# A two-layer cross-attention block on eight cores: high keys spread by VectorE from PSUM, attention's tiles interleaved on TensorE, output bias added to the tokens by GpSimd, low parts moved off VectorE

## The chip, the cores and the metric

The kernel runs on the 8 cores of one Trainium2 chip. The metric is device microseconds of one execution, taken on the slowest core; lower is better. No core talks to another, so each runs its own chain, and the one that ends last sets the time.

## The reference

The input is 4 batches of 512 tokens by 128 features, with 32 context rows per batch. Cut to its steps:

```python
x = x + xattn0(layernorm(x), ctx)        # 16 heads of 8, 32 keys: softmax(QK/sqrt(8)) V, then Wo and bo
x = x + moe0(layernorm(x))               # 8 experts 128->128, softmax gate, top 2 renormalised, bias be
x = x + mix1(ctx, layernorm(x))          # rows shifted; 8 rows of a rate-4 convolution; context rows placed
x = x + moe1(layernorm(x))               # 8 experts, silu(x w1) * (x w3) -> w2, H = 176, top 2 gates
```

## The kernel before, in words

Each core owns 256 tokens as two tiles of 128, HEAD (0) and TAIL (1). `ORDER = (TAIL, HEAD)`, so TAIL goes first everywhere. All arithmetic is fp32 in effect. Where a product must be fast it is done as three passes of the 32-bit "round" type: an operand is split into a high part (rounded) and a low part (the rest), and `three_passes` multiplies high by high, low by high and high by low. A plain fp32 product is issued once in the program and shows as two matmul records in the profile.

Every engine has its own program, written out by hand in order, and engines meet at semaphores: `wait_ge(s, n)` holds everything that stands behind it on that engine.

- Front. SyncE issues the loads in a fixed order: tokens `x`, `qk_in` (Wq, Wk, transposed context, their biases), then, once `x` has landed, `vo_in`, the bias row `rows`, `ffn0_in`, w1, w3, w2 and the rest. TensorE first runs 14 matmuls on zeros (`keep_clock(bank[5], WAKE)`), then the key product, one more idle matmul (`STAY`), the two transposes of the normalised tiles, the two query products, the value products (a row of bias, then `Wv`).
- Attention. The 32 keys are spread over 16 heads by a mask into `K_all`, 128 x 512, as high and low parts, both made by GpSimd from `KT_hi` (ScalarE) and `KT_lo` (VectorE). `ps_max` gives the row maxima (VectorE, `negmax`), four chunks of scores follow (`scores`, `less_maxima`), ScalarE takes exponentials, `values` sums them, and VectorE divides (`rden`, `attn`).
- Output. For each tile: transpose `attn`, a matmul of ones by the bias `bo`, a matmul that adds the tokens, then `Wo`.
- First feed-forward. Weights are split into `ffn0_hi` by VectorE, and `ffn0_lo` by GpSimd (first 512 columns) and VectorE (last 528 columns).
- Mixing layer, with `keep_clock` calls as filler on TensorE where it waits for VectorE.
- Second feed-forward. `first(c)` makes chunk c of 11 (six passes), into three pairs of banks used in a ring; ScalarE takes `silu`, VectorE multiplies (`gated`, `hidden`), `second(c)` sums the chunks. The first four chunks in `SECOND` read low parts of `hidden` made by GpSimd. The router (`route(1)`) starts from two small products of `xc1T`.

Of the kernel before, what the change touches and what calls it, by code (L numbers as in the profile page):

```python
# [14 lines left out]
def block_program(nc, x_rows, qk_pack, bias_rows, vo_pack, ffn0_pack, be, conv_pack, ctx_rows, w13_pack, w2_pack, out):  # L15
    f32 = mybir.dt.float32
# [61 lines left out]
    with es:  # L78
# [6 lines left out]
        def flat(v):  # L85
# [26 lines left out]
        bv, bo, conv_b = [rows[:, D * i:D * i + D] for i in range(3)]  # L112
        bg = rows[:, 3 * D:3 * D + E]
        vo_in = sb("vo_in", [P, 3 * D])
        Wv, Wo, ctxT_heads = [vo_in[:, D * i:D * i + D] for i in range(3)]
# [96 lines left out]
        w1_first_hi, ffn0_rest_lo = sem("w1_first_hi"), sem("ffn0_rest_lo")  # L212
        negmaxT_zeroed, gateT_zeroed, convZ_zeroed = sem("negmaxT_zeroed"), sem("gateT_zeroed"), sem("convZ_zeroed")

        k_psum, KT_hi, KT_lo, K_all_ready, v_psum, V_ready = (sem(s) for s in (
            "k_psum", "KT_hi_s", "KT_lo_s", "K_all_ready", "v_psum", "V_ready"))
# [75 lines left out]
        def _(pool):  # L292
# [27 lines left out]

            pool.wait_ge(masks_ready, 1)
            pool.wait_ge(xn_ready[0], TILES)
            for part, ready in ((hi, KT_hi), (lo, KT_lo)):
                pool.wait_ge(ready, 1)
                pool.tensor_tensor(K_all[part][:, :, :],
                                   KT_p[part][:, :].bitcast(f32).unsqueeze(1).broadcast_to([P, H, NKEY]),
                                   head_mask[:, :].unsqueeze(2).broadcast_to([P, H, NKEY]), ALU.mult
                                   ).then_inc(K_all_ready, 1)
# [25 lines left out]
        def _(act):  # L354
# [20 lines left out]
            act.wait_ge(k_psum, 1)  # L375
            act.activation(KT_p[hi][:, :], ps_keys[:, 0:NKEY], ACT.Identity, bias=bk_col).then_inc(KT_hi, 1)
# [3 lines left out]
            for t in ORDER:  # L380
                act.wait_ge(q_psum, turn(t))
                act.activation(q_p[hi][:, cols(t)], ps_q[t][:, 0:P], ACT.Identity, bias=bq_col).then_inc(q_hi, 1)
# [56 lines left out]
        def _(dve):  # L439
# [253 lines left out]
        def _(pe):  # L693
# [18 lines left out]
            pe.wait_ge(ld_qk, 16)  # L712
            pe.matmul(ps_keys[:, 0:NKEY], Wk, ctxT, start=True, stop=True).then_inc(k_psum, 1)
            keep_clock(bank[5], STAY)

            pe.wait_ge(ident_ready, 1)
            for t in ORDER:
                pe.wait_ge(xn_ready[0], turn(t))
                pe.transpose(ps_x1T[t][:, 0:P], xn[0][:, t, :], ident).then_inc(x1T_psum, 1)
            for t in ORDER:  # L720
                pe.wait_ge(x1T_ready, turn(t))
                pe.matmul(ps_q[t][:, 0:P], Wq, x1T[:, cols(t)], start=True, stop=True).then_inc(q_psum, 1)  # L722
# [6 lines left out]
            pe.wait_ge(K_all_ready, 1)  # L729
# [6 lines left out]
            pe.wait_ge(K_all_ready, 2)  # L736
# [254 lines left out]
```

## Time and profile before

| what | value |
|---|---|
| time, median of 3 runs | 46.78 us (46.75 to 46.89) |
| profiled execution, its own time | 46.84 us |
| span of its slowest core (core 1) | 45.0 us; the eight cores 42.9 to 45.0 us |
| busy: TensorE matmul / weight load | 40.1 us (89%) / 36.0 us (80%) |
| busy: VectorE, ScalarE, GpSimd | 29.8, 20.0, 22.7 us |
| the chain that ended last | TensorE 78%, DMA of `qk_in` 9%, VectorE 2%, ScalarE 2% |
| `vo_in` load | 192 KB, 2.8 us from issue to landing |
| `ffn0_in` load | 520 KB, 6.6 us from issue to landing |

The span runs from the first to the last instruction of a core; 46.84 - 45.0 = 1.84 us of the time lie around it. The granted clock of TensorE reads 1.000 for every core and stretch of this profile, so which of its levels it ran at has to be read from how long matmuls of one shape take. Durations of matmuls include their latency, so two that follow each other overlap in the timeline; the distance between their starts is what a matmul costs in a dense stream.

### The profile page before, as it was taken

The page shows a single profiled execution, that of the slowest core. Times are in us where ns is not written, and L with a number is a line of the kernel's source. Part 1 is how long each engine was busy: PE and PEld are TensorE (multiplying, and loading weights), DVE is VectorE, ACT ScalarE, POOL GpSimd, SP SyncE. Part 2 cuts the span into 40 slices and gives each one's busy share as a digit, 9 for nine tenths or more (in the row PEclk, how much of TensorE's full clock was granted, in tenths as well). Part 3 has the DMA queues.
Part 4 walks back from the last instruction along what each step waited for, and adds up shares of the span by engine and source line. Part 5 has one row for each costly group of instructions (what it writes and reads, how often), then busy time and mean ns, then how long its engine had stood idle before and what let it go on. Part 6 is the DMA issues. An engine that isn't in the chain of part 4 may idle for free.

```text
span 45.0 us, 802 instructions; the slowest of 8 cores (42.9 to 45.0 us)
## 1 busy us (share of the span) xinstructions
PE 40.1 (89%) x263; PEld 36.0 (80%) x263; DVE 29.8 (66%) x113; ACT 20.0 (45%) x53; POOL 22.7 (50%) x32
## 2 busy tenths in 40 slices
PE   0999489999999998999999999999999999999600
PEld 0997459987998895886999898599999999999300
DVE  2967320679998467899968489799198889980000
ACT  3940054304550354747994100519965798300200
POOL 4708049900969906004999414690780389830000
DMA  0364878989999721000000000000000000000012
GB/s 0 90 166 64 162 107 280 328 264 330 295 315 291 284 79 35 0 0 7 0 0 0 0 0 0 0 0 7 0 0 15 0 0 0 0 0 0 0 46 70
DMA packets 1350, 3.64 MB, mean 81 GB/s; under 512 B 169, under 2 KB 706, under 8 KB 1346
## 3 DMA queue, kind: packets, MB, share of 16 engines
q1 hardware_dynamic: 1346, 3.59, 28.1%
q8 instruction: 2, 0.03, 0.3%
q14 instruction: 2, 0.02, 0.1%
HBM read 3.46 MB, written 0.13 MB: 80 GB/s over the span
## 4 chain that ended last, share of the span: by engine, by line
PE 78%; DMA 9%; DVE 2%; ACT 2%; issue 1%; SPq 1%
DMA qk_in<-qk_pack 9%; PE banks L697 8%; PE banks L701 8%; PE banks L698 7%; PE bank L912 5%; PE banks L840 4%; PE banks L765 4%; PE bank L697 4%; PE bank L698 3%; PE bank L701 3%; PE bank L722 3%; PE banks L864 2%; PE banks L803 2%; PE banks L732 2%; PE banks L707 2%; PE banks L792 2%
## 5 line engine op out<-in xcount | busy, mean ns | idle before, releaser
L309 POOL TENSOR_TENSOR w_lo<-w_in,w_hi 128x768 fp32r<-128x768 f32 (+1 forms) x5 | 8.5, 1715 | 4.9 <-DVE weight L524 3.1
L697 PE MATMUL banks<-x1T_hi,w_hi 128*128 128x256 f32 x22 | 6.4, 293 | 0.0
L305 POOL TENSOR_TENSOR rstd<-mean_var,minus_half 128x1 f32<-128x1 f32 (+1 forms) x7 | 4.0, 571 | 4.8 <-DVE mean_var L459 4.8
L701 PE MATMUL banks<-x1T_lo,w_hi 128*128 128x256 f32 x22 | 6.3, 285 | 0.0
L698 PE MATMUL banks<-x1T_hi,w_lo 128*128 128x256 f32 x22 | 6.2, 281 | 0.0
L707 PE MATMUL banks<-idle_operand 128*128 128x256 f32 x19 | 4.6, 408 | 1.2 <-DVE idle_operand L532 1.2
L350 POOL TENSOR_TENSOR hidden_lo<-hidden,hidden_hi 128x512 fp32r<-128x512 f32 x3 | 3.9, 1295 | 2.3 <-ACT hidden_hi L429 2.2
L707 PEld LDWEIGHTS banks<-idle_operand 128*128 128x128 f32 x19 | 3.9, 299 | 1.2 <-DVE idle_operand L532 1.2
L668 DVE TENSOR_TENSOR gated<-banks,silu_h 128x512 f32<-128x512 f32 (+1 forms) x6 | 3.9, 643 | 1.5 <-ACT silu_h L425 1.4
L425 ACT ACTIVATE silu_h<-banks 128x256 f32<-128x256 f32 x11 | 4.0, 381 | 1.3 <-PE banks L701 1.3
L701 PEld LDWEIGHTS banks<-x1T_lo,w_hi 128*128 128x128 f32 x22 | 4.2, 189 | 0.0
L697 PEld LDWEIGHTS banks<-x1T_hi,w_hi 128*128 128x128 f32 x22 | 4.2, 190 | 0.0
L698 PEld LDWEIGHTS banks<-x1T_hi,w_lo 128*128 128x128 f32 x22 | 4.1, 188 | 0.0
L675 DVE TENSOR_TENSOR hidden<-bank,gated 128x512 f32<-128x512 f32 (+1 forms) x6 | 3.8, 640 | 0.1
L356 ACT ACTIVATE w_hi<-w_in 128x640 fp32r<-128x640 f32 (+1 forms) x4 | 3.1, 778 | 0.0
L912 PE MATMUL bank<-hidden,w_in 128*128 128x256 f32 x10 | 2.5, 379 | 0.0
L309 POOL TENSOR_TENSOR ffn_lo<-ffn_in,ffn_hi 128x512 fp32r<-128x512 f32 x1 | 1.4, 1408 | 2.1 <-DVE ffn_hi L577 2.1
L454 DVE BATCH_NORM_STATS2 bn<-banks 128x6 f32<-128x128 f32 x4 | 1.2, 299 | 1.9 <-PE banks L792 1.0
L840 PE MATMUL banks<-weighted,diagonals 128*128 128x128 f32 x16 | 2.3, 275 | 0.0
L840 PEld LDWEIGHTS banks<-weighted,diagonals 128*128 128x128 f32 x16 | 2.1, 191 | 0.1
L436 ACT ACTIVATE yT<-bank 128x256 f32<-128x256 f32 x1 | 0.4, 383 | 3.8 <-PE bank L912 3.8
L765 PE MATMUL banks<-V_aug,probsT 128*128 128x36 f32 x16 | 1.9, 276 | 0.0
(186 smaller groups left out, 106.4 us busy)
## 6 DMA issues: line engine op xcount, KB each, us to landing
w_in<-w_pack SPq DMA_DIRECT2D x3, 704.0 KB, 11.3
ffn_in<-ffn_pack SPq DMA_DIRECT2D x1, 520.0 KB, 6.6
conv_w<-conv_pack SPq DMA_DIRECT2D x1, 256.0 KB, 12.2
vo_in<-vo_pack SPq DMA_DIRECT2D x1, 192.0 KB, 2.8
qk_in<-qk_pack SPq DMA_DIRECT2D x1, 160.0 KB, 3.9
x<-x_rows SPq DMA_DIRECT2D x1, 128.0 KB, 2.1
out<-yT SPq DMA_DIRECT2D x1, 128.0 KB, 1.8
rows<-bias_rows SPq DMA_DIRECT2D x1, 1.5 KB
```

The source lines that it names most:

```text
L305: pool.tensor_tensor(rstd[:, k, at], mean_var[:, k, at, 1], minus_half[:, at], ALU.pow).then_inc(rstd_ready[k], 1)
L309: pool.tensor_tensor(part[lo][:, at], whole[:, at], part[hi][:, at].bitcast(f32), ALU.subtract).then_inc(low_ready, 1)
L350: pool.tensor_tensor(hidden_p[lo][:, PAIRS[n], :], hidden[:, PAIRS[n], :], hidden_p[hi][:, PAIRS[n], :].bitcast(f32), ALU.subtract).then_i ...
L425: act.activation(silu_h[:, c, :], h_bank(c, 0), ACT.Silu).then_inc(silu_ready, 1)
L668: dve.tensor_tensor(gated[:, PAIRS[n], :], h_banks(PAIRS[n], 1), silu_h[:, PAIRS[n], :], ALU.mult).then_inc(gated_ready, 1)
L675: dve.tensor_tensor(hidden[:, PAIRS[n], :], ps_gate[:, 0:S].unsqueeze(1).broadcast_to([P, width, S]), gated[:, PAIRS[n], :], ALU.mult).the ...
L697: pe.matmul(o, lhs[hi], rhs[hi], start=start, stop=False)
L698: pe.matmul(o, lhs[lo], rhs[hi], start=False, stop=False)
L701: return pe.matmul(o, lhs[hi], rhs[lo], start=False, stop=stop)
L707: pe.matmul(free_bank[:, 0:S], idle_operand[:, 0:P], idle_operand[:, :], start=True, stop=True)
L840: last = pe.matmul(ps_mix[t][:, 0:D], ident, weighted[:, t, e - DVE_E, :], start=(e == DVE_E), stop=(e == E - 1))
L912: pe.matmul(ps_y[:, 0:S], w2_in[:, P * c:P * c + P], hidden[:, c, :], start=False, stop=(c == SECOND[-1])).then_inc(y_psum, 1)
```

## The change

It has seven edits.

1. The high part of the spread keys, `K_all[hi]`, is made by one VectorE instruction straight from the key product in PSUM (add bias, multiply by the head mask), 128 x 512. `KT_hi` moves from ScalarE to VectorE behind it, `KT_lo` behind that. GpSimd makes only `K_all[lo]`.
2. On TensorE the key product stands between the two transposes, no longer ahead of both, and the idle matmul stands behind them.
3. The bias `bo` comes in as 128 equal rows in `vo_in` (256 KB in place of 192), and GpSimd adds it to the tokens once (`x_bo`); the output needs one matmul for tokens and bias where it had two.
4. The output of the two tiles is interleaved: transpose TAIL, start TAIL, transpose HEAD, finish TAIL, start HEAD, finish HEAD.
5. The last 528 columns of `ffn0_lo` move from VectorE to GpSimd. GpSimd's low part of w1 goes behind `deviation(1)`.
6. In the mixing layer, four idle matmuls ahead of the context product go, and two come behind the second inputs.
7. The router's products of the second feed-forward move behind chunk 0 of `first`, and ScalarE makes `x1T_hi` ahead of `xc1T`.

```diff
-            for part, ready in ((hi, KT_hi), (lo, KT_lo)):
-                pool.wait_ge(ready, 1)
-                pool.tensor_tensor(K_all[part][:, :, :],
...
+            pool.wait_ge(KT_lo, 1)
+            pool.tensor_tensor(K_all[lo][:, :, :], KT_p[lo][:, :].bitcast(f32).unsqueeze(1).broadcast_to([P, H, NKEY]),
+                               head_mask[:, :].unsqueeze(2).broadcast_to([P, H, NKEY]), ALU.mult).then_inc(K_all_lo, 1)
+            pool.wait_ge(ld_x, 16)
+            pool.wait_ge(ld_vo, 16)
+            pool.tensor_tensor(x_bo[:, :, :], x[:, :, :], bo_rows.unsqueeze(1).broadcast_to([P, TILES, D]), ALU.add
...
-            low_part(ffn0_p, ffn0_in, PIECES0[0], ffn0_hi, ffn0_lo)
+            for n, at in enumerate(PIECES0):
+                low_part(ffn0_p, ffn0_in, at, ffn0_hi, ffn0_lo, n + 1)
...
+            deviation(1)
             low_part(w1_p, w13_in[:, 0, :], PIECES[0], w1_first_hi, w1_lo)
-            deviation(1)
...
+            x_high(1)
             act.wait_ge(xcT_psum, TILES)
             act.activation(xc1T[:, :], ps_xcT[:, 0:S], ACT.Copy).then_inc(xcT_ready, 1)
-            x_high(1)
...
+            dve.scalar_tensor_tensor(K_all[hi][:, :, :], ps_keys[:, 0:NKEY].unsqueeze(1).broadcast_to([P, H, NKEY]), bk_col,
+                                     head_mask[:, :].unsqueeze(2).broadcast_to([P, H, NKEY]), ALU.add, ALU.mult
+                                     ).then_inc(K_all_hi, 1)
+            dve.tensor_scalar(KT_p[hi][:, :], ps_keys[:, 0:NKEY], bk_col, None, ALU.add).then_inc(KT_hi, 1)
...
-            dve.wait_ge(ffn0_hi, 2)
-            dve.tensor_tensor(ffn0_p[lo][:, PIECES0[1]], ffn0_in[:, PIECES0[1]], ffn0_p[hi][:, PIECES0[1]].bitcast(f32), ALU.subtract
-                              ).then_inc(ffn0_rest_lo, 1)
...
+            attention_transposed(TAIL)
+            start_output(TAIL)
+            attention_transposed(HEAD)
+            attention_output(TAIL)
+            start_output(HEAD)
+            attention_output(HEAD)
...
-            keep_clock(bank[3], 4)
...
+            keep_clock(bank[0], 2)
...
             for c in range(NCH):
                 first(c)
                 if c == 0:
+                    route_logits()
                     residual(HEAD)
```

TensorE in the front, before: behind the 14 idle matmuls stand the key product (`banks<-qk_in`), an idle matmul and the transposes of the normalised tiles (`diagonals,xn`).

```order
L707 MATMUL banks<-idle_operand 128x256 x13
L713 MATMUL banks<-qk_in 128x32 [waits ld_qk]
L707 MATMUL banks<-idle_operand 128x256
L719 MATMUL banks<-diagonals,xn 128x128 [waits xn_ready0,ident_ready]
L719 MATMUL banks<-diagonals,xn 128x128 [waits xn_ready0]
L722 MATMUL bank<-x1T,qk_in 128x128 [waits x1T_ready] x2
```

And with the change:

```order
L714 MATMUL banks<-idle_operand 128x256 x13
L723 MATMUL banks<-diagonals,xn 128x128 [waits xn_ready0,ident_ready]
L726 MATMUL banks<-qk_in 128x32 [waits ld_qk]
L723 MATMUL banks<-diagonals,xn 128x128 [waits xn_ready0]
L714 MATMUL banks<-idle_operand 128x256
L730 MATMUL bank<-x1T,qk_in 128x128 [waits x1T_ready] x2
```

The transpose of TAIL stands now ahead of the wait for the load `ld_qk`, which held both transposes.

VectorE in the front, before: behind the normalised tiles stand the low keys, the low queries, the maxima, and later the split of the first feed-forward's weights, with its low part ahead of the attention's division (`rden`).

```order
L470 TENSOR_SCALAR xn<-x,mean_var,rstd 128x128 [waits rstd_ready0] x2
L559 SCALAR_TENSOR_TENSOR KT_lo<-banks,qk_in,KT_hi 128x32 [waits KT_hi_s]
L563 SCALAR_TENSOR_TENSOR q_lo<-bank,qk_in,q_hi 128x128 [waits q_hi_s] x2
L568 TENSOR_REDUCE negmax<-banks 128x16 [waits max_psum] x2
L571 TENSOR_TENSOR V_aug<-banks,key_head_mask 128x16x8 [waits v_psum]
L577 CAST ffn_hi<-ffn_in 128x512 [waits ld_ffn0]
L577 CAST ffn_hi<-ffn_in 128x528
L579 TENSOR_TENSOR ffn_lo<-ffn_in,ffn_hi 128x528 [waits ffn0_hi_s]
L581 MEMSET gate0T 128x256
L586 RECIPROCAL rden<-banks 128x16 [waits pv_psum]
```

And with the change:

```order
L472 TENSOR_SCALAR xn<-x,mean_var,rstd 128x128 [waits rstd_ready0] x2
L563 SCALAR_TENSOR_TENSOR K_all_hi<-banks,qk_in,head_mask 128x512 [waits masks_ready,ld_qk,k_psum]
L566 TENSOR_SCALAR KT_hi<-banks,qk_in 128x32
L568 SCALAR_TENSOR_TENSOR KT_lo<-banks,qk_in,KT_hi 128x32 [waits KT_hi_s]
L572 SCALAR_TENSOR_TENSOR q_lo<-bank,qk_in,q_hi 128x128 [waits q_hi_s] x2
L577 TENSOR_REDUCE negmax<-banks 128x16 [waits max_psum] x2
L580 TENSOR_TENSOR V_aug<-banks,key_head_mask 128x16x8 [waits v_psum]
L586 CAST ffn_hi<-ffn_in 128x512 [waits ld_ffn0]
L586 CAST ffn_hi<-ffn_in 128x528
L588 MEMSET gate0T 128x256
L593 RECIPROCAL rden<-banks 128x16 [waits pv_psum]
```

Two instructions came in ahead of the low keys, one of them 128 x 512, and the 128 x 528 low part ahead of `rden` is gone.

TensorE at the start of the second feed-forward, before: the router's products (`ffn_in,xc1T`) stand between the last transposes and chunk 0.

```order
L803 MATMUL banks<-diagonals,xn 128x128 [waits xn_ready3] x2
L885 MATMUL banks<-ffn_in,xc1T 128x8 [waits xcT_ready]
L885 MATMUL banks<-ffn_in,xc1T 128x8
L697 MATMUL banks<-x1T_hi,w_hi 128x256 [waits w1_lo_s,xT_hi_s1]
L698 MATMUL banks<-x1T_hi,w_lo 128x256
L701 MATMUL banks<-x1T_lo,w_hi 128x256 [waits xT_lo_s1]
L697 MATMUL banks<-x1T_hi,w_hi 128x256 [waits w3_lo_s]
L698 MATMUL banks<-x1T_hi,w_lo 128x256
L701 MATMUL banks<-x1T_lo,w_hi 128x256
L875 MATMUL bank<-diagonals,x 128x128 [waits x3_ready]
```

And with the change:

```order
L813 MATMUL banks<-diagonals,xn 128x128 [waits xn_ready3] x2
L704 MATMUL banks<-x1T_hi,w_hi 128x256 [waits w1_lo_s,xT_hi_s1]
L705 MATMUL banks<-x1T_hi,w_lo 128x256
L708 MATMUL banks<-x1T_lo,w_hi 128x256 [waits xT_lo_s1]
L704 MATMUL banks<-x1T_hi,w_hi 128x256 [waits w3_lo_s]
L705 MATMUL banks<-x1T_hi,w_lo 128x256
L708 MATMUL banks<-x1T_lo,w_hi 128x256
L896 MATMUL banks<-ffn_in,xc1T 128x8 [waits xcT_ready]
L896 MATMUL banks<-ffn_in,xc1T 128x8
L885 MATMUL bank<-diagonals,x 128x128 [waits x3_ready]
```

The router's products stand behind the six passes of chunk 0.

## Rows read from the trace of the kernel before

**Rows 1.** Spans of the cores: microseconds from first to last instruction, granted clock.
```profile
...
core 1: 45.0 us, clock 1.000
core 2: 43.9 us, clock 1.000
...
```

**Rows 2.** Timeline, TensorE, core 1, front: start, duration, instructions.
```profile
...
5.15 0.64 PE L713 MATMUL banks<-qk_in 128*128 128x32 f32 x2 [0.61 <-DMA qk_in<-qk_pack]
...
5.96 0.63 PE L719 MATMUL banks<-diagonals,xn 128*128 128x128 f32 x2
6.74 1.22 PE L722 MATMUL bank<-x1T,qk_in 128*128 128x128 f32 x4 [0.15 <-ACT x1T L379]
...
8.47 1.20 PE L732 MATMUL banks<-K_all_hi,q_hi 128*128 128x512 f32 x2
9.47 0.41 PE L697 MATMUL bank<-q_hi,K_all_hi 128*128 128x256 f32 x1
...
```

**Rows 3.** Timelines, VectorE, ScalarE, GpSimd, core 1, front.
```profile
...
4.12 0.35 DVE L470 TENSOR_SCALAR xn<-x,mean_var,rstd 128x128 f32<-128x128 f32 x1 [0.29 <-POOL rstd L305]
...
9.28 1.29 DVE L568 TENSOR_REDUCE negmax<-banks 128x16 f32<-128x512 f32 x2 [0.53 <-PE banks L732]
...
5.83 0.29 ACT L376 ACTIVATE KT_hi<-banks,qk_in 128x32 fp32r<-128x32 f32 x1 [3.08 <-PE banks L713]
...
7.29 1.04 POOL L325 TENSOR_TENSOR K_all_lo<-KT_lo,head_mask 128x512 fp32r<-128x512 f32 x1
...
```

**Rows 4.** Timelines, TensorE and VectorE, core 2, attention.
```profile
...
6.54 0.71 PE L732 MATMUL banks<-K_all_hi,q_hi 128*128 128x512 f32 x2
...
10.03 1.90 PE L765 MATMUL banks<-V_aug,probsT 128*128 128x36 f32 x16
13.05 0.33 PE L785 MATMUL bank<-diagonals,attn 128*128 128x128 f32 x1 [1.12 <-DVE attn L588]
...
10.63 1.66 DVE L579 TENSOR_TENSOR ffn_lo<-ffn_in,ffn_hi 128x528 fp32r<-128x528 f32 x1
...
```

**Rows 5.** Timeline, TensorE, core 3, front.
```profile
...
6.78 0.40 PE L725 MATMUL banks<-rows,ones 128*128 128x128 f32 x2
...
```

**Rows 6.** Timelines, VectorE and TensorE, core 1, attention's output.
```profile
...
14.48 0.29 DVE L588 TENSOR_TENSOR attn<-banks,rden 128x128 f32<-128x128 f32 x1
...
14.16 0.33 PE L785 MATMUL bank<-diagonals,attn 128*128 128x128 f32 x1
...
14.86 0.49 PE L792 MATMUL banks<-vo_in,aT 128*128 128x128 f32 x2
...
15.82 0.49 PE L792 MATMUL banks<-vo_in,aT 128*128 128x128 f32 x2
...
```

**Rows 7.** Timelines, VectorE and TensorE, core 1, around the token mix's input.
```profile
...
24.76 0.35 DVE L470 TENSOR_SCALAR xn<-x,mean_var,rstd 128x128 f32<-128x128 f32 x1
...
23.83 0.72 PE L707 MATMUL banks<-idle_operand 128*128 128x256 f32 x4
...
25.37 0.23 PE L860 MATMUL banks<-diagonals,xn 16*128 16x16 f32 x1
...
```

**Rows 8.** Timelines of four engines, core 1, second feed-forward.
```profile
...
29.21 0.58 DVE L476 TENSOR_TENSOR x1T_lo<-banks,x1T_hi 128x128 fp32r<-128x128 f32 x2 [0.24 <-ACT x1T_hi L361]
...
29.06 0.61 PE L885 MATMUL banks<-ffn_in,xc1T 128*128 128x8 f32 x4
...
29.86 0.37 PE L701 MATMUL banks<-x1T_lo,w_hi 128*128 128x256 f32 x1
...
38.65 0.28 PE L697 MATMUL bank<-hidden_hi,w_hi 128*128 128x256 f32 x1
...
32.00 1.35 ACT L425 ACTIVATE silu_h<-banks 128x256 f32<-128x256 f32 x4
...
37.05 2.70 POOL L350 TENSOR_TENSOR hidden_lo<-hidden,hidden_hi 128x512 fp32r<-128x512 f32 x2 [0.17 <-ACT hidden_hi L429]
...
```

More of the change, by code:

```diff
@@ L111, in block_program @@
         rows = sb("rows", [P, bias_rows.shape[1]])
[L112 to L115, printed above, removed]
+        bv, conv_b = [rows[:, D * i:D * i + D] for i in range(2)]
+        bg = rows[:, 2 * D:2 * D + E]
+        vo_in = sb("vo_in", [P, 4 * D])
+        Wv, Wo, ctxT_heads, bo_rows = [vo_in[:, D * i:D * i + D] for i in range(4)]
+        x_bo = sb("x_bo", [P, TILES, D])
         ffn0_in = sb("ffn0_in", [P, W0])
@@ L211, in block_program @@
         idle_ready, eps_ready = sem("idle_ready"), sem("eps_ready")
-        w1_first_hi, ffn0_rest_lo = sem("w1_first_hi"), sem("ffn0_rest_lo")
+        w1_first_hi, x_bo_ready = sem("w1_first_hi"), sem("x_bo_ready")
         negmaxT_zeroed, gateT_zeroed, convZ_zeroed = sem("negmaxT_zeroed"), sem("gateT_zeroed"), sem("convZ_zeroed")
-        k_psum, KT_hi, KT_lo, K_all_ready, v_psum, V_ready = (sem(s) for s in (
-            "k_psum", "KT_hi_s", "KT_lo_s", "K_all_ready", "v_psum", "V_ready"))
+        k_psum, KT_hi, KT_lo, K_all_hi, K_all_lo, v_psum, V_ready = (sem(s) for s in (
+            "k_psum", "KT_hi_s", "KT_lo_s", "K_all_hi_s", "K_all_lo_s", "v_psum", "V_ready"))
         x1T_psum, x1T_ready, q_psum, q_hi, q_lo, max_psum, negmax_ready, e_psum, probs_ready, pv_psum, attn_ready = (
@@ L719, in _ @@
                 pe.transpose(ps_x1T[t][:, 0:P], xn[0][:, t, :], ident).then_inc(x1T_psum, 1)
+                if turn(t) == 1:
+                    pe.wait_ge(ld_qk, 16)
+                    pe.matmul(ps_keys[:, 0:NKEY], Wk, ctxT, start=True, stop=True).then_inc(k_psum, 1)
+            keep_clock(bank[5], STAY)
             for t in ORDER:
@@ L774, in _ @@
                 values(c, t)
-            def start_output(t):
-                pe.matmul(ps_o[t][:, 0:D], ones[:, :], bo, start=True, stop=False)
-            def add_tokens(t):
-                pe.matmul(ps_o[t][:, 0:D], ident, x[:, t, :], start=False, stop=False)
+            pe.wait_ge(x_bo_ready, 1)
             def attention_transposed(t):
@@ L785, in attention_transposed, with start_output, attention_output @@
                 pe.transpose(ps_aT[t][:, 0:P], flat(attn[:, t, :, :]), ident).then_inc(aT_psum, 1)
-            for t in ORDER:
-                attention_transposed(t)
-                start_output(t)
-                add_tokens(t)
+            def start_output(t):
+                pe.matmul(ps_o[t][:, 0:D], ident, x_bo[:, t, :], start=True, stop=False)
+            def attention_output(t):
                 pe.wait_ge(aT_ready, turn(t))
                 pe.matmul(ps_o[t][:, 0:D], aT[:, t, :], Wo, start=False, stop=True).then_inc(o_psum, 1)
+            attention_transposed(TAIL)
[4 more added lines that the diff above has]
+            attention_output(HEAD)
             pe.matmul(ps_bg[:, 0:E], ones[:, :], bg, start=True, stop=True).then_inc(bg_psum, 1)
-            pe.wait_ge(ffn0_lo, 1)
-            pe.wait_ge(ffn0_rest_lo, 1)
             keep_clock(bank[7], 5)
+            pe.wait_ge(ffn0_lo, len(PIECES0))
             def transposed(k, rows_of, ready):
@@ L881, in _, with route_logits @@
             transposed(1, xn[NORM[1]], xn_ready[NORM[1]])
-            pe.wait_ge(xcT_ready, 1)
-            for t in ORDER:
-                last = pe.matmul(ps_logits[1][:, E * t:E * t + E], xc1T[:, cols(t)], ffn0_in[:, XW + E:XW + 2 * E],
-                                 start=(turn(t) == 1), stop=(turn(t) == TILES))
-            last.then_inc(logit_psum[1], 1)
+            def route_logits():
+                pe.wait_ge(xcT_ready, 1)
+                for t in ORDER:
+                    last = pe.matmul(ps_logits[1][:, E * t:E * t + E], xc1T[:, cols(t)], ffn0_in[:, XW + E:XW + 2 * E],
+                                     start=(turn(t) == 1), stop=(turn(t) == TILES))
+                last.then_inc(logit_psum[1], 1)
             def first(c):
@@ L960 @@
     shared = {
-        "bias_rows": np.concatenate([a[f"L0_xattn_{n}"] for n in ("bv", "bo")] + [a["L1_xattn_conv_b"], a["L0_ffn_bg"]])[None],
+        "bias_rows": np.concatenate([a["L0_xattn_bv"], a["L1_xattn_conv_b"], a["L0_ffn_bg"]])[None],
         "ffn0_pack": join(by_row(a["L0_ffn_We"]), a["L0_ffn_Wg"], a["L1_ffn_w_router"].T),
```

22 lines of the change are left out of this document (10 added, 12 removed).

## The prediction

> **What bounds the kernel now.** I read the spans of the cores first. Core 1 ends last with 45.0 us, core 2 has 43.9 [rows 1], and the eight reach from 42.9 up. The program is the same on all, so the first question is where core 1 loses over a microsecond. The chain that ended last is TensorE's for 78% and the `qk_in` load for 9%, so I followed TensorE's timeline on core 1 and set the others beside it.
>
> Core 1's `qk_in` lands late. TensorE has stood idle 0.61 us when the key product starts at 5.15, and both transposes stand behind it (5.96), then the queries (6.74) [rows 2]. It also runs at the lower of its two levels (1.2 and 2.4 GHz) for a long time. The granted clock reads 1.000 and does not show it; the matmuls do. A 128 x 256 pass takes 0.41 us at 9.47 [rows 2], and 0.28 at 38.65 [rows 8]. Core 3 had no such gap, and its two bias passes at 6.78 take 0.40 us together [rows 5], the higher level. So core 1 pays twice: the late load, and three microseconds more at half rate. Its maxima product starts at 8.47 [rows 2], core 2's at 6.54 [rows 4].
>
> The other cores have another brake. On core 2 `values` ends at 10.03 + 1.90 = 11.93, but `attn` is transposed only at 13.05, after 1.12 us of idling for VectorE, which was busy until 12.29 with the low part of the first weights (10.63 + 1.66) [rows 4]. On core 1 that wait does not exist: the transpose starts at 14.16 as TensorE comes free [rows 6]. From there both have the same left: 45.0 - 14.16 = 30.84 us, 43.9 - 13.05 = 30.85 [rows 1, 4, 6]. The kernel is thus the front of its worst core plus one common rest.
>
> **The sum for core 1, front.** The transpose of TAIL needs only its tile, ready at 4.12 + 0.35 = 4.47 [rows 3], so it starts as the idle matmuls end, near 4.57, and is copied out before the load lands. The key product still starts at 5.15. The transpose of HEAD follows near 5.6, the idle matmul near 5.75, and the query product of TAIL near 5.96, where the first transpose was. That is 0.78 us earlier than 6.74 [rows 2]. Behind it stand two queries and two value products.
>
> The keys: ScalarE read the product at 5.83, and GpSimd then spread the low part from 7.29 to 8.33 [rows 3]. Now VectorE reads at 5.83. A 128 x 512 multiply-add from PSUM is not in the trace. Its nearest row is the maximum over 128 x 512 from PSUM, two in 1.29 [rows 3], so 0.65 to 0.75; I take 0.75. Then `KT_hi` 0.2 and `KT_lo` 0.25, and GpSimd's 1.04 from 7.1, so the low keys come near 8.15 where they came at 8.33. The high keys come near 6.6, long before their product. A price at either end moves this by 0.1 us.
>
> If the clock stays low as before, the maxima product starts near 7.68 in place of 8.47, and the rest of attention is 0.75 earlier, since the high level comes in at the same moment and a little less work is left for it.
>
> If it rises as on core 3, near 6.8, the last two front products and all scores run at the high level. The maxima product then starts near 7.26, 0.72 later than core 2's 6.54, and core 2's own stretch from there to the end of `values` follows [rows 4]: 11.93 + 0.72 = 12.65. That is 14.16 - 12.65 = **1.51 us** earlier. I take this case. The transpose now fills half of the idle 0.61 us, and the queries no longer wait for a copy, so TensorE stands without work for about 0.3 us ahead of 6.8 where it stood 0.61 + 0.15 us [rows 2]; core 3 stood about 0.15 and had risen.
>
> **Attention's division.** VectorE's 1.66 us go to GpSimd [rows 4]. For core 2 that returns the 1.1 us of waiting, for core 1 nothing as it stands; with its earlier `values` the cover would have gone, so the edit is what lets the 1.51 through. GpSimd's two low parts, each nearer 1.66 than 1.04 us [rows 3, 4], lie between 11 and 14.2, and TensorE wants them near 15; cover 0.9 us. `x_bo` (256 columns, about half of 1.04) [rows 3] and 64 KB more of `vo_in` (0.2 us on later loads) are covered on GpSimd and VectorE by their waits for `ffn0_in`.
>
> A row and a page differ here. On VectorE 528 columns took 1.66 us [rows 4] while GpSimd did a like part of 512 beside it. The Trainium skill, GPSIMD Engine Reference, section Engine selection, calls GpSimd about twice as slow for two-input elementwise work; an estimate by it, 3.3 us for the moved part, would end near 16 and cost TensorE up to 1 us; the row of VectorE's 1.66 does not bear out that it is the faster engine here. The same page's Specifications say that the two engines share SBUF interfaces when VectorE has two SBUF inputs, which would explain VectorE's slow row.
>
> **Output.** HEAD's `attn` is ready at 14.48 + 0.29 = 14.77 [rows 6]. Before, its transpose waited for the whole of TAIL's output; the last product started at 15.82. Now it runs near 14.82 with 0.29 to its end, the copy of 0.28 follows, and the last product starts near 15.50. Gain **0.33 us**, between 0.2 (if TAIL's product, now behind the transpose, is late for VectorE) and 0.5.
>
> **Mixing layer.** Four idle matmuls from 23.83 go, two come. The first product of the normalised tile stood at 25.37 although its input was ready at 24.76 + 0.35 = 25.11 [rows 7]. The bound is 25.15; **0.22 to 0.26 us** gained, I take 0.26.
>
> **Second feed-forward.** Here the change costs. Chunk 0's third pass at 29.86 waits for `x1T_lo`, made by 29.21 + 0.58 = 29.79. The router's four passes from 29.06 (ends 29.67) filled that wait, so they were free [rows 8]. Behind chunk 0 they lie in a full stream: four passes at 0.11 us, **0.44 us**. ScalarE's new order gains nothing, because `x1T_hi` of HEAD was bound by its transpose. And the logits come 1.36 us later (31.03 for 29.67), with them the exponentials, the load of the silu table and the first silu (33.36 for 32.00) [rows 8]. From there I replayed VectorE, ScalarE and GpSimd by their durations. The banks of chunk 0 come free near 34.8, TensorE wants them at 35.0. The second low part of `hidden`, done at 37.05 + 1.35 = 38.40 before, comes near 39.35, and TensorE wants it at 38.65 + 0.44 = 39.09 [rows 8]: a new stall of **0.29 us**. Together +0.73, between 0.44 (no stall) and 1.1 (each link 0.1 later, and a wait at the banks too).
>
> **Sum.** -1.51 - 0.33 - 0.26 + 0.73 = -1.37 us. Against the profiled execution's 46.84, 0.06 over the median, that is 45.47; I say 45.5.
>
> **Rivals.**
> - The clock of the worst core still rises only near 10. For it: 0.3 us of idling stays before the key product. Against: core 3. Then -0.75 - 0.33 - 0.26 + 0.73 = -0.61, 46.2 us. Chance 0.27.
> - The load lands on time on all cores, or the worst core is one like core 2. Then 43.9 - 1.05 + 0.14 = 43.0, with 1.84 around it 44.8 us. For it: seven of eight cores are so. Against: the runs' three times lie within 0.14 us, so the worst core is bad each time. Chance 0.1.
> - Slower: the clock of one core rises later than before, since the idle matmul and the queries come at other moments. Attention after 10 is some 4 us; at half rate it costs about 1.8 more, 46.2 + 1.8 = 48 us. It decides from a rise later than about 11.2, where half rate has eaten the 0.61. Nothing in eight cores shows so late a rise. Chance 0.05.
> - The moved low part takes twice its 1.66 us on GpSimd. It then ends near 15.9 where TensorE wants it near 15: +0.5 to 1, 46.2 us. GpSimd's 1.04 us for 512 columns [rows 3] speaks against it. Chance 0.05. It is the case of the page's rule above.
> - The gain is eaten: low clock and a second feed-forward at its bad end, 46.84 - 0.61 + 0.37 = 46.6. Chance 0.05.
>
> My forecast holds 0.48. The range runs from 44.9 to 46.4 us. A difference of 0.3% (0.14 us) is about what can be told from none. Faster 0.89, same 0.04, slower 0.07.
>
> **What would show it.** On the worst core: the transpose of TAIL ahead of the key product, the queries near 6.0, matmuls of 0.28 us before 8; `attn` transposed near 12.7, with no wait for VectorE on any core; HEAD's last output product 0.7 us behind TAIL's; the first transposed token product 0.26 us nearer; the first silu 3.5 us behind the third pass of chunk 0 where it was 2.14 (less than 2.8 and my last part is wrong), and an idle gap at the third chunk of the last products. Passes of 0.41 us after 9 would make it 46.2.

## The result, and the profile after

The changed kernel took 46.12 us, the median of 4 executions (45.39, 45.53, 46.72, 46.75), and the kernel before 46.84 (46.75 to 46.92). The ratio of 0.9706 (0.9662 to 0.975, faster) compares the two executions near 45.4 us with the four of before, since executions more than 1.5% over a kernel's fastest, or with a whole die at a lower clock, are left out of ratios here and below. Over all four the medians differ by 0.72 us, or 1.5%, and two of the four gained next to nothing. A median of 46.12 describes none of the four, and the spans of the cores say why. In the profiled execution, of 46.72 us, seven cores lie at 43.0 to 43.5 us and one at 44.9:

```profile
...
core 3: 44.9 us, clock 0.999
...
core 7: 43.2 us, clock 1.000
...
```

In the two executions of 45.39 and 45.53 us no core is above 43.7. In the other one of 46.75 core 5 has 44.9.

TensorE on core 3, front. Columns are start, duration, engine and line, operation, and in brackets the idle time before it and what ended it; this answers [rows 2]:

```profile
...
4.70 0.44 PE L723 MATMUL banks<-diagonals,xn 128*128 128x128 f32 x1 [0.15 <-DVE xn L472]
5.13 0.64 PE L726 MATMUL banks<-qk_in 128*128 128x32 f32 x2
5.58 0.45 PE L723 MATMUL banks<-diagonals,xn 128*128 128x128 f32 x1
...
6.04 1.15 PE L730 MATMUL bank<-x1T,qk_in 128*128 128x128 f32 x4
...
7.70 1.20 PE L740 MATMUL banks<-K_all_hi,q_hi 128*128 128x512 f32 x2
...
10.26 0.54 PE L704 MATMUL banks<-q_hi,K_all_hi 128*128 128x256 f32 x1
10.62 0.30 PE L705 MATMUL banks<-q_hi,K_all_lo 128*128 128x256 f32 x1
...
```

The order works as written. TAIL's transpose is ahead of the key product, the queries start at 6.04 in place of 6.74, and no gap above 0.15 us is left before them. Yet each pass still takes 0.41 us, and the level rises only inside the passes of 10.26 to 10.62 (0.54, then 0.30), later than on core 1 before, where the last slow pass of the scores started at 9.68. Core 7, in the same execution, already had the high level:

```profile
...
6.42 0.75 PE L740 MATMUL banks<-K_all_hi,q_hi 128*128 128x512 f32 x2
7.56 0.38 PE L704 MATMUL bank<-q_hi,K_all_hi 128*128 128x256 f32 x1 [0.39 <-POOL K_all_lo L325]
...
```

VectorE, GpSimd and TensorE on core 3 around attention's end, to set beside [rows 3, 4, 6]:

```profile
...
5.80 0.75 DVE L563 SCALAR_TENSOR_TENSOR K_all_hi<-banks,qk_in,head_mask 128x512 fp32r<-128x512 f32 x1 [0.72 <-PE banks L726]
...
14.19 0.29 DVE L595 TENSOR_TENSOR attn<-banks,rden 128x128 f32<-128x128 f32 x1
...
7.17 1.04 POOL L325 TENSOR_TENSOR K_all_lo<-KT_lo,head_mask 128x512 fp32r<-128x512 f32 x1 [2.48 <-DVE KT_lo L568]
...
10.41 2.67 POOL L310 TENSOR_TENSOR ffn_lo<-ffn_in,ffn_hi 128x512 fp32r<-128x512 f32 x2 [0.74 <-DVE ffn_hi L586]
...
13.96 0.30 PE L789 MATMUL bank<-diagonals,attn 128*128 128x128 f32 x1
...
14.70 0.41 PE L796 MATMUL banks<-vo_in,aT 128*128 128x128 f32 x2
...
15.23 0.49 PE L796 MATMUL banks<-vo_in,aT 128*128 128x128 f32 x2
...
```

The spread of the high keys took 0.75 us. Both low parts are GpSimd's now, two in 2.67. `attn` is transposed with no wait, at 13.96 for 14.16 before. The last product of the output starts 1.27 behind the first transpose, for 1.66 before, and 0.53 behind TAIL's, where I had said 0.7.

TensorE and ScalarE on core 3 from the mixing layer on, to set beside [rows 7, 8]:

```profile
...
24.20 0.48 PE L714 MATMUL banks<-idle_operand 128*128 128x256 f32 x2
24.62 0.23 PE L870 MATMUL banks<-diagonals,xn 16*128 16x16 f32 x1
...
28.76 0.39 PE L704 MATMUL banks<-x1T_hi,w_hi 128*128 128x256 f32 x1 [0.37 <-ACT x1T_hi L364]
...
29.11 0.37 PE L708 MATMUL banks<-x1T_lo,w_hi 128*128 128x256 f32 x1
...
29.67 0.51 PE L896 MATMUL banks<-ffn_in,xc1T 128*128 128x8 f32 x4
...
38.47 0.36 PE L704 MATMUL bank<-hidden_hi,w_hi 128*128 128x256 f32 x1
...
32.44 1.49 ACT L427 ACTIVATE silu_h<-banks 128x256 f32<-128x256 f32 x5
...
```

The first normalised product starts 10.66 behind the first transpose of `attn` (before 25.37 - 14.16 = 11.21), chunk 0 starts 14.80 behind it (before 15.37), and the last product ends 13.54 behind chunk 0's first pass (before 12.88). That is -0.57 and +0.66, so the common rest is +0.09 us. What made executions of 45.4 us possible is ahead of all that.

### The profile page after: what moved, and what is told of

Read it like the earlier page. It is cut to its first block, busy times and chain, and to the rows that moved or that the text cites. A ratio compares the mean times of both kernels' runs of the same rounds, so it can differ in the third digit from the quotient of the medians.

```text
span 44.9 us, 796 instructions; the slowest of 8 cores (43.0 to 44.9 us)
## 1 busy us (share of the span) xinstructions
PE 40.2 (90%) x257; PEld 35.9 (80%) x257; DVE 28.8 (64%) x114; ACT 19.7 (44%) x52; POOL 23.5 (52%) x33
## 4 chain that ended last, share of the span: by engine, by line
PE 79%; DVE 6%; DMA 5%; issue 2%; ACT 1%; POOL 1%
PE banks L704 8%; PE banks L708 8%; PE banks L705 7%; PE bank L923 5%; DMA x<-x_rows 5%; PE bank L704 4%; PE banks L850 4%; PE banks L773 4%; PE bank L705 4%; PE bank L708 4%; PE banks L874 2%; PE bank L730 2%; PE banks L813 2%; PE banks L740 2%; PE banks L723 2%
## 5 line engine op out<-in xcount | busy, mean ns | idle before, releaser
L310 POOL TENSOR_TENSOR ffn_lo<-ffn_in,ffn_hi 128x512 fp32r<-128x512 f32 (+1 forms) x2 | 2.7, 1356 | 0.7 <-DVE ffn_hi L586 0.7
L325 POOL TENSOR_TENSOR K_all_lo<-KT_lo,head_mask 128x512 fp32r<-128x512 f32 x1 | 1.0, 1045 | 2.5 <-DVE KT_lo L568 2.5
L431 ACT ACTIVATE hidden_hi<-hidden 128x512 fp32r<-128x512 f32 x3 | 1.9, 633 | 0.5 <-DVE hidden L682 0.4
```

The costliest lines, as they stand in the source:

```text
L310: pool.tensor_tensor(part[lo][:, at], whole[:, at], part[hi][:, at].bitcast(f32), ALU.subtract).then_inc(low_ready, 1)
```

## The experiments

Every kernel was timed with the kernel before on the same chip; on these chips that one took 46.92 to 47.37 us (medians of 11). The experiments stand in groups of four: the first four ran on one chip, the next four on a second, the last four on a third. Since the spans of the cores are listed for each execution, I also count in how many one core has kept the lower level or lost the high one: a span over 44.3 us, or over 43.7 where edit 7 is undone and the rest is 0.6 shorter. I call it a bad core. By that count the kernel before had one in 32 of 33 executions; the one without took 45.65 us, only 0.1 to 0.3 over the changed kernel's good ones. The count mixes causes, which the mean granted clock of a core tells apart in part: core 3 above, slow in the front only, reads 0.999, and such cores in the profiles below read 0.995 or more; the cores that are seen to lose the high level behind a wait read 0.927 to 0.964.

**Edit 2 alone.** The kernel before with the key product between the transposes:

```diff
+                if turn(t) == 1:
+                    pe.wait_ge(ld_qk, 16)
+                    pe.matmul(ps_keys[:, 0:NKEY], Wk, ctxT, start=True, stop=True).then_inc(k_psum, 1)
```

> The kernel before with edit 2 alone: the key product stands between the two transposes, the idle matmul behind them, and ScalarE copies TAIL's transpose ahead of KT_hi. My theory: the time is set by whether one core keeps the lower clock level until about 10 us, and this order makes that rarer. Then executions fall in two groups, about 46.5 us where a core keeps it (span 44.7) and about 45.8 where none does (worst core like core 2 before, 43.9, which still waits for VectorE). Rival, the level is incidental and the gain comes from the shorter output, mixing layer and division: 46.7 to 46.8 in every execution.

Measured: 47.79 us, no better than the kernel before beside it (47.37, single executions from 46.72 to 51.56), and no theory had that. On its worst core (47.2 us) the front was quick. Its VectorE and TensorE:

```profile
...
12.20 0.77 DVE L578 CAST ffn_hi<-ffn_in 128x512 fp32r<-128x512 f32 x2 [2.62 <-DMA ffn_in<-ffn_pack]
13.00 1.65 DVE L580 TENSOR_TENSOR ffn_lo<-ffn_in,ffn_hi 128x528 fp32r<-128x528 f32 x1
...
15.42 0.47 PE L787 MATMUL bank<-diagonals,attn 128*128 128x128 f32 x1 [2.41 <-DVE attn L589]
15.69 0.63 PE L780 MATMUL banks<-rows,ones 128*128 128x128 f32 x2
...
```

The same core in stretches of 1 us. Columns are the stretch and its length, busy time and count of TensorE, its weight loads, VectorE, ScalarE and GpSimd, then the granted clock, DMA share and GB/s:

```profile
...
14.00:15.00 1.00, 0.00 (x0) 0.00 (x0) 1.00 (x3) 0.00 (x0) 0.97 (x2) 0.91 0.87 297
15.00:16.00 1.00, 0.58 (x3) 0.58 (x4) 0.79 (x4) 0.07 (x1) 0.92 (x2) 0.50 0.94 384
16.00:17.00 1.00, 1.00 (x7) 1.00 (x7) 0.00 (x0) 0.21 (x1) 1.00 (x1) 0.50 0.57 225
17.00:18.00 1.00, 1.00 (x6) 1.00 (x5) 0.50 (x2) 0.58 (x2) 0.22 (x1) 0.50 0.21 78
18.00:19.00 1.00, 1.00 (x10) 1.00 (x9) 0.44 (x2) 0.33 (x1) 0.00 (x0) 0.88 0.08 16
...
```

`ffn0_in` was late by 2.62 us, VectorE's low part of 1.65 stood ahead of the division, and TensorE waited 2.41. Then its granted clock was 0.50 until past 18 us; `rows,ones` took 0.63 for 0.39. So there is a second way to a bad core, which I had counted only as a wait: the low part on VectorE costs the wait and the half rate behind it. On core 5 a wait of 0.67 was followed by the same level, while core 2 before waited 1.12 [rows 4] and kept the high one, so the length of the wait doesn't decide it by itself. Core 2 of this profile, too, waited 1.34 and read 1.000.

**More idle matmuls at the start.** The kernel before with three more:

```diff
-    WAKE, STAY = 14, 1
+    WAKE, STAY = 17, 1
```

> The kernel before with 17 idle matmuls at the start in place of 14, so that TensorE works until about 5.3 us and the late load of qk_in leaves no gap. Theory: no core keeps the lower level beyond about 7 us, so no 128 x 256 pass of 0.41 us after 8 on any core; the worst core is one like core 2, up to 0.4 later at the front, 45.7 to 46.2 us in every execution. Rival, the level does not hang on the gap: the idle matmuls only push the key product back, 46.8 to 47.3 us.

Measured: 47.49 us, ratio 1.0102 (1.0006 to 1.0199): no gain, and whether there is a small loss stays unclear. No core in its profile had passes of 0.41 us after 8 us. The worst (45.7 us) waited 1.40 for VectorE, and had half rate behind that:

```profile
...
13.88 0.33 PE L785 MATMUL bank<-diagonals,attn 128*128 128x128 f32 x1 [1.40 <-DVE attn L588]
...
```

and in stretches:

```profile
...
17.00:18.00 1.00, 1.00 (x6) 1.00 (x6) 0.64 (x4) 0.00 (x0) 0.70 (x1) 0.50 0.15 53
...
```

**The gap filled.** The changed kernel, with two idle matmuls between TAIL's transpose and the wait for `qk_in`:

```diff
                 if turn(t) == 1:
+                    keep_clock(bank[5], 2)
                     pe.wait_ge(ld_qk, 16)
```

> The changed kernel with two more idle matmuls between TAIL's transpose and the wait for qk_in, which fill what is left of the gap. Theory: no core keeps the lower level, all executions lie together at 45.4 to 45.7 us, spans within 0.6 us of each other. Rival, how the front is filled does not decide it: two groups as with the change, 45.6 and 46.9 us, both later by the two idle matmuls where the load is early.

Measured: 45.94 us, ratio 0.977 (0.9697 to 0.9844); five executions within 45.76 to 46.26, and no core of its profile with a slow front. (The sixth took 49.65; the four cores of one die read 0.845 to 0.896.) The two groups are gone, for a price of about 0.4 us over the good executions of the changed kernel, which was not timed beside it.

**Edit 7 undone.** The changed kernel with the router's products ahead of chunk 0:

```diff
-                if c == 0:
-                    route_logits()
```

> The changed kernel with edit 7 undone: the router's products ahead of chunk 0 again, xc1T ahead of x1T_hi. Theory: the four passes were free in TensorE's wait for x1T_lo and cost 0.44 us behind chunk 0, with 0.1 to 0.2 us of stall at the third chunk of the last products. So 0.6 us less than the changed kernel: 44.8 us where no core keeps the lower level, 46.1 where one does; from chunk 0's first pass to the last product 12.9 us in place of 13.5. Rival, the new order hides as much as it costs (x1T_hi is made earlier): within 0.15 us of the changed kernel, 45.3 to 45.5.

Measured: 45.69 us, ratio 0.9532 (0.9421 to 0.9642). Its two executions without a bad core took 44.82 and 44.83, against 45.39 and 45.53: 0.6 us. In the profiled one core 6 kept the lower level until 10.07 and had 44.0. Its chunk 0 and its last products:

```profile
...
28.57 0.36 PE L704 MATMUL banks<-x1T_hi,w_hi 128*128 128x256 f32 x1
...
39.92 1.46 PE L922 MATMUL bank<-hidden,w_in 128*128 128x256 f32 x6
```

From the first pass to the end that is 12.81 us, where core 3 of the changed kernel needed 13.54: 0.73 us.

**Edit 5 alone.** The kernel before with the last 528 columns of the low part on GpSimd:

```diff
-            dve.tensor_tensor(ffn0_p[lo][:, PIECES0[1]], ffn0_in[:, PIECES0[1]], ffn0_p[hi][:, PIECES0[1]].bitcast(f32), ALU.subtract
-                              ).then_inc(ffn0_rest_lo, 1)
```

> The kernel before with edit 5 alone: both low parts of the first feed-forward's weights on GpSimd. My theory now has two causes of a bad core: at the front TensorE keeps its lower level until about 10 us (a), and where ffn0_in lands late VectorE's low part of 1.66 us holds the attention's division, TensorE stands 1.4 to 2.4 us and falls to its lower level (b). This edit takes away (b) only: no core with a granted clock near 0.962 and no wait for attn over 0.5 us; worst core about 44.9 by (a), 46.6 to 46.8 us. Rival, the low part costs only its own wait: one core in ten keeps a clock of 0.962 as before.

Measured: 46.45 us. No core of its profile waited at `attn`. Two had the slow front (44.8 and 45.2 us, with waits of 0.42 and 0.41 for `qk_in`), while core 3 waited 0.60 and had the high level by its maxima product. One execution without a bad core took 45.45, what the whole change gives in such a one.

**Edit 5 undone.** The changed kernel with that part back on VectorE:

```diff
-            for n, at in enumerate(PIECES0):
-                low_part(ffn0_p, ffn0_in, at, ffn0_hi, ffn0_lo, n + 1)
+            low_part(ffn0_p, ffn0_in, PIECES0[0], ffn0_hi, ffn0_lo)
```

> The changed kernel with edit 5 undone: the second low part is VectorE's again, ahead of the division. Theory: (b) comes back. Where ffn0_in lands after 9.8, TensorE waits 1 to 2.4 us for attn, some cores show a clock of 0.962 and spans of 45 and more, and the time is 46.3 to 47.5 us. Rival, the front (a) is all that matters: within 0.3 us of the changed kernel, 45.4 to 45.7 where no core keeps the lower level.

Measured: 46.18 us, ratio 0.9778 (0.9655 to 0.9901), by its median no different from the changed kernel. But the waits are back, 0.32, 0.58 and 1.21 us on three cores of the profiled execution, and behind the last of them the half rate, in a core of 46.7 us (core 7, 44.7 us, had the slow front):

```profile
...
13.39 0.30 PE L790 MATMUL bank<-diagonals,attn 128*128 128x128 f32 x1 [1.21 <-DVE attn L596]
...
```

and in stretches:

```profile
...
15.00:16.00 1.00, 1.00 (x7) 1.00 (x7) 0.96 (x6) 0.06 (x1) 0.24 (x1) 0.57 0.76 284
...
17.00:18.00 1.00, 1.00 (x6) 1.00 (x6) 0.71 (x4) 0.73 (x1) 1.00 (x1) 0.50 0.07 16
...
```

**Edit 1 undone.** The changed kernel with GpSimd spreading both parts of the keys, from ScalarE's `KT_hi`:

```diff
-            dve.scalar_tensor_tensor(K_all[hi][:, :, :], ps_keys[:, 0:NKEY].unsqueeze(1).broadcast_to([P, H, NKEY]), bk_col,
+            for part, ready, made in ((hi, KT_hi, K_all_hi), (lo, KT_lo, K_all_lo)):
```

> The changed kernel with edit 1 undone: KT_hi on ScalarE behind TAIL's copy, both spread keys on GpSimd. Theory: VectorE's two instructions delay KT_lo by 0.9 us but GpSimd had 1.04 us of the high keys ahead of it, so scores start within 0.2 us of the changed kernel; the maxima product now waits for GpSimd (high keys at about 6.5), up to 0.3 later. 0 to 0.3 us slower. Rival, the spread on VectorE holds the low keys back: 0.1 to 0.3 us faster.

Measured: 45.67 us, ratio 0.9768 (0.9673 to 0.9864). Its good executions took 45.36 to 45.48, the changed kernel's 45.39 and 45.53. The edit is worth nothing that can be measured so, with the two kernels not timed side by side.

**Router first, one idle matmul in the gap.** Edit 7 undone, and:

```diff
                 if turn(t) == 1:
+                    keep_clock(bank[5], 1)
```

> The changed kernel with edit 7 undone and one idle matmul between TAIL's transpose and the wait for qk_in. Theory: 0.6 us from the router as measured, and cores that keep the lower level at the front become rare for 0.1 to 0.2 us on all cores: 44.9 to 45.1 us in nearly every execution, spans all within 0.8 us. Rival, one idle matmul is too little: one core in 30 keeps it, and such executions take 45.7.

Measured: 45.71 us (45.58 to 45.80), one group, but not a good one: the slowest core had 43.8 to 44.0 in each execution. In the profile that was core 2, which still waited 0.16 for `qk_in` and had the lower level until 9.69. But that holds for the profile alone. In the other five executions the slowest core reads 0.955 to 0.960, which a slow front alone doesn't give (core 2 read 1.000). Cores 4 and 5 of the profile, 43.4 us each, read 0.958 and 0.959 with a quick front; they lost clock at the end, as the last section shows. So this kernel had a third kind of bad core, and only 2 of its 6 executions had a core over the bound that reads 0.99 or more. It doesn't show that one idle matmul is too little.

**Router first, two idle matmuls.** This one joins what had helped:

```diff
-                    keep_clock(bank[5], 1)
+                    keep_clock(bank[5], 2)
```

> The changed kernel with edit 7 undone and two idle matmuls between the transpose of TAIL and the wait for qk_in. If the two kinds of bad core are the whole story, every execution should lie together: no core with passes of 0.41 us after 9 us, attn transposed on all cores between 12.1 and 13.0 without a wait, all spans up to 43.3, time 45.1 to 45.4 us (44.8 of the undisturbed executions with edit 7 undone, plus up to 0.4 for the two idle matmuls). If the held level comes at random whatever TensorE does, one execution in two has a core near 44 to 44.8 and the times split between 44.9 and 46.2.

Measured: **45.08 us** (45.03 to 45.18, six executions), and no core above 43.4 in any of them. TensorE on core 3:

```profile
...
4.74 0.77 PE L714 MATMUL banks<-idle_operand 128*128 128x256 f32 x2
5.32 0.43 PE L727 MATMUL banks<-qk_in 128*128 128x32 f32 x2
...
7.34 0.72 PE L741 MATMUL banks<-K_all_hi,q_hi 128*128 128x512 f32 x2
...
```

It beats both kernels: 1.04 us under the changed kernel's median of 46.12 (not timed beside it), and 1.95 under the 47.03 that the kernel before took beside it, with a bad core in 10 of 11 executions. The 0.63 us under the run with one idle matmul can't be put down to the second one: here no core read below 0.99 in any execution, on another chip, and there the slowest did in five of six.

**The output tile by tile.** The same, with edit 4 undone:

```diff
-            attention_transposed(TAIL)
-            start_output(TAIL)
-            attention_transposed(HEAD)
...
+            for t in ORDER:
+                attention_transposed(t)
+                start_output(t)
+                attention_output(t)
```

> The same, with edit 4 undone as well: transpose, tokens and Wo of TAIL, then of HEAD. The prediction's term for the output says 0.33 us more than the run beside it (0.2 to 0.5): 45.4 to 45.7 us, with the last product of the output starting about 1.0 us behind the first one instead of 0.55. Rival: the later work waits for VectorE's layer norm of TAIL, not for HEAD's output, and the interleaving gains nothing, under 0.1 us.

Measured: 45.39 us; the four executions without a bad core 45.27 to 45.45, their middle 45.31, so 0.23 us over the run beside it. Of the other two, 46.21 had a core of 44.4 us that read 1.000, and 47.57 one of 45.8 that read 0.925, though VectorE has no low part here. The first transpose and the last product on core 0, this kernel first, then the one with edit 4:

```profile
...
12.82 0.30 PE L790 MATMUL bank<-diagonals,attn 128*128 128x128 f32 x1
...
14.45 0.49 PE L797 MATMUL banks<-vo_in,aT 128*128 128x128 f32 x2
...
```

```profile
...
12.79 0.30 PE L790 MATMUL bank<-diagonals,attn 128*128 128x128 f32 x1
...
14.07 0.49 PE L797 MATMUL banks<-vo_in,aT 128*128 128x128 f32 x2
...
```

1.63 and 1.28 us: 0.35 on the path, of which 0.23 reaches the end.

**Edit 5 and seventeen idle matmuls.** The kernel before with both and nothing else:

```diff
-    WAKE, STAY = 14, 1
+    WAKE, STAY = 17, 1
...
-            low_part(ffn0_p, ffn0_in, PIECES0[0], ffn0_hi, ffn0_lo)
+            for n, at in enumerate(PIECES0):
+                low_part(ffn0_p, ffn0_in, at, ffn0_hi, ffn0_lo, n + 1)
```

> The kernel before with edit 5 alone and three more idle matmuls at the start (17), nothing else of the change. If the time of before is set by the two kinds of bad core and the rest of the change sums to near nothing (-0.57 for output and mixing, +0.66 for the second feed-forward), both gone gives 45.4 to 45.9 us in nearly all executions, 1 us under before, with no core above 43.9. If either edit needs the others, it stays between 46.2 and 46.8.

Measured: 46.63 us, a miss. Two executions took 45.62 and 45.65, as expected with both kinds of bad core gone. But four had one core of 44.8 to 45.1, although the key product doesn't wait. They read 0.994 to 0.998, as cores with a slow front do, but the profiled execution was a good one, so which mechanism they had wasn't seen.

**Edit 2 undone.** The changed kernel with the key product first:

```diff
+            pe.wait_ge(ld_qk, 16)
+            pe.matmul(ps_keys[:, 0:NKEY], Wk, ctxT, start=True, stop=True).then_inc(k_psum, 1)
+            keep_clock(bank[5], STAY)
             pe.wait_ge(ident_ready, 1)
```

> The changed kernel with edit 2 undone: the key product and its wait for qk_in stand ahead of both transposes again. By the theory that the idle time ahead of the key product keeps TensorE at the lower level, more executions have a core with passes of 0.41 us near 10 us, and the median rises from 46.1 to 46.7, with single executions at 45.5. By the rival that edit 2 has no part in it, the times split as the changed kernel's did, with a median of 45.5 to 46.3.

Measured: 46.84 us against 47.03 of the kernel before beside it, nearly all of the gain gone; five of six executions had a bad core, and each reads 0.997 or 1.000. Cores 5 and 3 of its profile, key product and maxima:

```profile
...
5.14 0.64 PE L721 MATMUL banks<-qk_in 128*128 128x32 f32 x2 [0.60 <-DMA qk_in<-qk_pack]
...
8.46 0.77 PE L739 MATMUL banks<-K_all_hi,q_hi 128*128 128x512 f32 x1
...
```

```profile
...
5.42 0.41 PE L721 MATMUL banks<-qk_in 128*128 128x32 f32 x2 [0.88 <-DMA qk_in<-qk_pack]
...
7.54 0.71 PE L739 MATMUL banks<-K_all_hi,q_hi 128*128 128x512 f32 x2
...
```

Core 5 is core 1 of before again [rows 2]. Core 3 waited longer, 0.88 us, and still got the high level. So the length of the gap doesn't fix it for a core: core 3 of the changed kernel had the slow front with no gap above 0.15.

Executions with a bad core, by what stands ahead of the key product (without edit 2 alone and the three idle matmuls alone, which have VectorE's low part and a bad core in all 13). The last column counts only those in which a core over the bound reads 0.99 or more, as with a slow front:

| TensorE ahead of the key product | kernels | with a bad core | with one that reads 0.99 or more |
|---|---|---|---|
| load awaited before both transposes | edits 5 alone, 5 with 17 idle, 2 undone | 14 of 18 | 14 of 18 |
| TAIL's transpose, nothing or one idle matmul | the change, edits 7, 5 or 1 undone, router first with one | 17 of 28 | 9 of 28 |
| TAIL's transpose and two idle matmuls | the gap filled, router first with two, output by tile | 4 of 18 | 2 of 18 |

The step from the first row to the others, where edit 2 comes in, also shows in the last column on single chips: 5 of 6 (edit 5 alone) against 4 of 18 (edit 5 undone, edit 1 undone, router first with one) on the second, 5 of 6 (edit 2 undone) against 1 of 12 (router first with two, output by tile) on the third. Those kernels differ in other edits as well. The step from the second row to the third, 9 of 28 to 2 of 18, is a hint and no more: the rows differ in their chips, and the bound is a choice.

Edits 3 and 6 were never undone by themselves; edit 3's part in the shorter output and edit 6's in the mixing layer are read from timelines alone.

## Why the prediction was right, and where not

I had said 45.5 us, range 44.9 to 46.4. The median of 46.12 is inside the range, but by luck: it is the middle of two groups, two executions without a bad core, which took what I forecast (45.39, 45.53), and two with one (46.72, 46.75), which lie above my range. That it comes near my first rival (46.2) says nothing for that rival, since no execution took that. Step by step:

- **The kernel as front of its worst core plus a common rest** holds: 30.84 us before, 30.94 after. But "worst core" meant to me core 1 of one profile. It is a draw over eight cores in every execution, and I should have asked how often each kind of bad core comes. The three close times before meant that nearly every execution draws one, not that the worst core is one fixed case. My choice of 45.5 over 46.2 rested on core 3 of before, one core in one execution.
- **The front, -1.51** is the step that failed. The order gave what I said (queries at 6.04 for my 5.96, the maxima at 7.70 for 7.68 at the low level). The level did not follow on core 3: it rose near 10.5 and the front gained 0.20. Even my lower case, -0.75, assumed that the rise stays at its moment; it came some 0.5 later, so what was gained ahead of it was mostly lost behind it. The slower rival had that mechanism, at a larger size. On the other cores of that execution the maxima start at 6.42 to 6.78 with the high level, and `attn` is transposed at 12.11 to 12.59, near the 12.65 of the case I took.
- **The keys** took 0.75, as estimated from the maximum's row, but undoing the edit cost nothing that could be measured.
- **Attention's division.** The wait is gone on every core of the profile, as said. GpSimd's two parts took 2.67 together, 1.34 each, where VectorE took 1.65 to 1.66 for 528 columns. A nearer row than the 1.04 us that I used stood in the trace of before, GpSimd's own part of 512 columns on core 2, beside VectorE's of 1.66:

```profile
...
10.33 1.39 POOL L309 TENSOR_TENSOR ffn_lo<-ffn_in,ffn_hi 128x512 fp32r<-128x512 f32 x1 [2.20 <-DVE ffn_hi L577]
...
```

By that the rule of the Trainium skill (GPSIMD Engine Reference, Engine selection), that GpSimd is about twice as slow for two inputs, is not borne out in this place; an estimate by it, 3.3 us, was 2 us too long, and its rival is out. No row here has this instruction on VectorE with GpSimd idle throughout, so what each engine does to the other stays open. What I missed is the worth of the edit: the wait of up to 2.4 us is followed by half rate on that core, in spans of 45.7 to 47.2 us.
- **Output, -0.33**: -0.39 on core 3's timeline, 0.35 in the pair above, 0.23 at the end. **Mixing, -0.26**: both terms together were -0.55 to the first normalised product, so it got about 0.16.
- **Second feed-forward, +0.73**: measured +0.66 against the kernel before, and +0.73 against the changed kernel with edit 7 undone. The router's four passes cost 0.36 for my 0.44, the first silu is 3.33 behind the third pass for my 3.5, and the stall at the third chunk is 0.12 (38.47, where 38.35 would be without) for my 0.29. Without its last edit the change would be faster by 0.6 to 0.7 us where no core is bad.

So -0.33 - 0.26 + 0.73 = +0.14 against +0.09 measured, and the gain is in how often a core has a bad front or a late division. That edit 2 and edit 5 each bear on this is shown (46.84 us without edit 2; waits and half rate back without edit 5). For edit 5 the link is not one to one: waits of 1.12 and 1.34 us left the high level alone, and with the edit in place single cores still read 0.962 (edit 7 undone, the execution of 46.40 us) and 0.925 (output by tile, 47.57), of which no trace was kept. What decides the level in the front stays open. The length of the wait doesn't by itself, and with three more idle matmuls at the start, beside edit 5, 4 of 6 executions still had a core that reads like a slow front.

## What to carry to other kernels

When eight equal cores are timed by the slowest, read which kinds of bad core there are and how often each comes, from the spans and the granted clocks of several executions, before costing a change on one of them; two kernels with the same count of bad cores can have them for different reasons. Work that is hidden on TensorE (the router's products in a wait) becomes a cost when it moves into a full stream, however early its result was. Read a wait of TensorE by the duration of the matmuls behind it too, and try work or one or two idle matmuls in a wait for a load: with two, 2 of 18 executions had a core that reads like a slow front, with one or none 9 of 28.

## What the runs showed of the hardware

The rise to the high level in the front comes at one of two times. In the 14 profiles of this case, 8 cores each, 104 cores start their last matmuls of lower-level duration by 6.8 us, and 8 cores between 8.3 and 10.3 us; none lies between. A core that misses the first time loses over a microsecond (`attn` transposed at 13.96 us on core 3 of the changed kernel, at 12.11 to 12.59 on the others). So what stands ahead of the key product can change how often a core misses it, as the counts above suggest; it doesn't move the rise along with the gap, as my forecast had it.

In the router-first kernel with one idle matmul, core 4 lost some clock at the end, in a stream of matmuls without a gap:

```profile
...
25.00:30.00 5.00, 4.97 (x37) 4.42 (x38) 3.65 (x21) 2.82 (x7) 2.83 (x3) 1.00 0.01 2
30.00:35.00 5.00, 5.00 (x43) 5.00 (x43) 4.32 (x7) 3.62 (x10) 2.84 (x3) 0.95 0.01 3
35.00:42.00 7.00, 5.88 (x35) 5.08 (x33) 2.88 (x6) 1.57 (x4) 2.14 (x2) 0.81 0.00 0
...
```

```profile
...
33.45 0.28 PE L705 MATMUL banks<-x1T_hi,w_lo 128*128 128x256 f32 x1
...
34.34 0.30 PE L708 MATMUL banks<-x1T_lo,w_hi 128*128 128x256 f32 x1
34.48 0.30 PE L704 MATMUL banks<-x1T_hi,w_hi 128*128 128x256 f32 x1
...
```

Passes took 0.30 us for 0.28, and stood 0.13 apart for 0.12, with a granted clock of 0.81 that is neither of the two levels. Half rate would have put them 0.21 apart, as 8.70 and 8.91 us were on core 3 of the changed kernel. The Trainium skill (TensorE: Matmul & The Clock Gate, section Seeing it yourself) describes a third state beside the two levels, in which a peak-current limit takes a whole die to 13/16 of the full clock. The level agrees, as 13/16 is 0.8125; the whole die doesn't in this profile, where cores 4 and 5 read 0.81 from 35 us on and cores 6 and 7 of the same die 1.00. In three other executions of this kernel all four cores of that die read 0.957 to 0.960 over the whole span. From the first transpose of `attn` to the end core 4 needed 31.16 us (43.4 - 12.24), and core 0, at the full clock, 30.23 (42.8 - 12.57): 0.93 us. In the profile that core wasn't the last; in the other five executions the slowest core reads like it, so there it most likely set the time.
